# Output projection and layer norm of three row tiles placed among the last batch's attention, and linear value projections during the fourth tile's norm

## The diff under test

The last batch's attention, the four output projections, their norms and the eight key and value projections are put in another order on every engine. The three weight blocks get tensors of their own, and all low parts of them come from GpSimd. The copies of the last batch's transposed probabilities all go to ScalarE (half of them were VectorE's). The banks in PSUM of the output projections, the transposes and projections 0 to 7 are chosen anew. Cut to its core:

```diff
-        def qkv_cols(part):
-            if part < 4:
-                return slice(0, KT), slice(D + P * part, D + P * (part + 1))
-            if part < 8:
-                return slice(part - 4, part - 3), slice(2 * D, 3 * D)
-            return slice(0, KT), slice(P * (part - 8), P * (part - 7))
+        def qkv_weights(i):
+            if i < 4:
+                return w_qkv[:, i, 2 * D:3 * D], wlv_hi[:, i, :], wlv_lo[:, i, :]
+            raw, hi, lo = (D, wlk_hi, wlk_lo) if i < 8 else (0, wlq_hi, wlq_lo)
+            cols = slice(P * (i % 4), P * (i % 4 + 1))
+            return w_qkv[:, :, raw + cols.start:raw + cols.stop], hi[:, :, cols], lo[:, :, cols]
+        QKV_ORDER = (4, 5, 6, 0, 1, 2, 3, 7, 8, 9, 10, 11)
+        QKV_AT = {n: i + 1 for i, n in enumerate(QKV_ORDER)}
...
-        LN_BANK, RES_BANK = (2, 4), (0, 0)
+        LN_BANK, RES_BANK = 2, ((7, 0, 1, 7), (0, 1, 2, 3))
...
-            return n % 4 if n < 8 else n - 4
+            return n if n < 8 else n - 4
         def qkv_count(n, who):
-            return sum(who in by for by in QKV_BY[:n + 1])
+            return sum(who in QKV_BY[m] for m in QKV_ORDER[:QKV_AT[n]])
+        def rows_copied(b, ht, pr):
+            if b == B - 1:
+                return pT_done[0], (B - 1) * KT + 2 * ht + pr + 1
+            return pT_done[pr], b * KT + ht + 1
...
-            pool.wait_ge(xn_done, 2 * NT)
+            def weights_low(parts):
+                for i in parts:
+                    raw, hi, lo = qkv_weights(i)
+                    pool.wait_ge(qkv_hi_done, i + 1)
+                    pool.tensor_tensor(lo, raw, hi.bitcast(F32), ALU.subtract).then_inc(qkv_lo_done, 1)
+            weights_low(range(4))
+            pool.wait_ge(v_ps, B * NS)
             pool.memset(v_bd[:], 0.0).then_inc(vbd_zero, 1)
             pool.wait_ge(vbd_zero, 1)
             for par in range(2):
                 rows = slice(L * par, L * (par + 1))
                 pool.memset(v_bd[rows, :, :, par, HD:HD + 1], 1.0).then_inc(vbd_zero, 1)
             pool.wait_ge(vbd_zero, 3)
-            for part in range(4, 12):
-                tiles, cols = qkv_cols(part)
-                pool.wait_ge(qkv_hi_done, part + 1)
-                pool.tensor_tensor(wqkv_lo[:, tiles, cols], w_qkv[:, tiles, cols],
-                                   wqkv_hi[:, tiles, cols].bitcast(F32), ALU.subtract).then_inc(qkv_lo_pool, 1)
+            weights_low(range(4, 12))
...
-            probs_T_out(B - 1)
+            def last_probs_T_out(ht):
+                for pr in range(2):
+                    act.wait_ge(pT_ps, (B - 1) * PAIRS + 2 * ht + pr + 1)
+                    act.copy(probs_T[:, ht % 2, pr].rearrange("p s c -> p (s c)"), bank(TRANS[ht % 2][pr])).then_inc(pT_done[0], 1)
             def qkv_high(parts):
-                for part in parts:
-                    tiles, cols = qkv_cols(part)
-                    act.copy(wqkv_hi[:, tiles, cols], w_qkv[:, tiles, cols]).then_inc(qkv_hi_done, 1)
+                for i in parts:
+                    raw, hi, lo = qkv_weights(i)
+                    act.copy(hi, raw).then_inc(qkv_hi_done, 1)
             def heads_high(n, halves, ht):
-                act.wait_ge(qkv_ps, n + 1)
+                act.wait_ge(qkv_ps, QKV_AT[n])
                 for pr in range(2):
                     rows = slice(64 * pr, 64 * (pr + 1))
                     act.copy(halves[rows, ht, pr, :], ps[rows, qkv_bank(n), :]).then_inc(high_done, 1)
-            ln_std(1)
-            act.wait_ge(x_done, NT)
+            def values_out(n):
+                act.wait_ge(qkv_ps, QKV_AT[n])
+                act.wait_ge(vbd_zero, 3)
+                act.copy(v_bd[0:L, n - 4, :, 0, 0:HD],
+                         ps[0:L, qkv_bank(n), :].rearrange("p (h c) -> p h c", c=HD)).then_inc(qkv_act, 1)
             act.wait_ge(wqkv_in, 16)
             qkv_high(range(4))
-            xn_high(1)
+            ln_std(1, (0,))
+            last_probs_T_out(0)
+            ln_std(1, (1,))
+            last_probs_T_out(1)
+            ln_std(1, (2,))
+            last_probs_T_out(2)
+            last_probs_T_out(3)
+            for t in range(NT - 1):
+                xn_high_linear(t)
+            act.wait_ge(o_ps, B * KT)
             qkv_high(range(4, 8))
+            ln_std(1, (3,))
+            values_out(4)
+            values_out(5)
+            xn_high_linear(NT - 1)
+            values_out(6)
             for n in range(4):
                 heads_high(n, kl_halves, n)
                 qkv_high((8 + n,))
...
             for i in range(2):
                 act.activation(proj_hi[:, :, i, :], proj_twice[:], ACT.Identity,
                                scale=head_mask[:, i:i + 1]).then_inc(proj_hi_done, 1)
-            for n in range(4, 8):
-                act.wait_ge(qkv_ps, n + 1)
-                act.wait_ge(vbd_zero, 3)
-                act.copy(v_bd[0:L, n - 4, :, 0, 0:HD],
-                         ps[0:L, n % 4, :].rearrange("p (h c) -> p h c", c=HD)).then_inc(qkv_act, 1)
+            values_out(7)
...
-            def residual_ln(k, xn, ahead_of_last=None):
-                for t in range(NT):
-                    if ahead_of_last and t == NT - 1:
-                        ahead_of_last()
-                    dve.wait_ge(xbias_done, NT * (k - 1) + t + 1)
-                    dve.wait_ge(res_ps, NT * (k - 1) + t + 1)
-                    dve.tensor_tensor(x[:, t, :], bank(RES_BANK[k - 1] + t), x[:, t, :], ALU.add).then_inc(x_done, 1)
-                    dve.wait_ge(x_done, NT * (k - 1) + t + 1)
-                    ln_stats(t)
-                    ln_rows(k, t, xn)
+            def residual_ln(k, t, xn):
+                dve.wait_ge(xbias_done, NT * (k - 1) + t + 1)
+                dve.wait_ge(res_ps, NT * (k - 1) + t + 1)
+                dve.tensor_tensor(x[:, t, :], bank(RES_BANK[k - 1][t]), x[:, t, :], ALU.add).then_inc(x_done, 1)
+                dve.wait_ge(x_done, NT * (k - 1) + t + 1)
+                ln_stats(t)
+                ln_rows(k, t, xn)
...
+            def xn_low_linear(t):
+                toks = slice(P * t, P * (t + 1))
+                dve.wait_ge(xn_hi_done, KT + t + 1)
+                dve.tensor_tensor(xn_lo[:, :, toks], bank(t).rearrange("p (k c) -> p k c", k=KT),
+                                  xn_hi[:, :, toks].bitcast(F32), ALU.subtract).then_inc(xn_split, 1)
...
             step(B - 1, 1, more=False)
-            probs_T_out(B - 1)
+            for t in range(NT - 1):
+                residual_ln(1, t, xn_lin)
+            xn_low_linear(0)
             o_out(B - 1)
-            residual_ln(1, xn_lin)
...
+            def values_out(n):
+                dve.wait_ge(qkv_ps, QKV_AT[n])
+                dve.wait_ge(vbd_zero, 3)
+                dve.tensor_copy(v_bd[L:P, n - 4, :, 1, 0:HD],
+                                ps[L:P, qkv_bank(n), :].rearrange("p (h c) -> p h c", c=HD)).then_inc(qkv_dve, 1)
+            values_out(4)
+            values_out(5)
+            xn_low_linear(NT - 1)
+            values_out(6)
             for n in range(4):
-                if n < 3:
-                    qkv_low(n + 1)
                 heads_low(n, kl_halves, n)
+            values_out(7)
             for i in range(2):
                 dve.wait_ge(proj_hi_done, i + 1)
                 dve.scalar_tensor_tensor(out=proj_lo[:, :, i, :], in0=proj_twice[:], scalar=head_mask[:, i:i + 1],
                                          in1=proj_hi[:, :, i, :].bitcast(F32), op0=ALU.mult,
                                          op1=ALU.subtract).then_inc(proj_split, 1)
-            for n in range(4, 8):
...
+            def linear_transpose(t):
+                pe.wait_ge(xn_done, NT + t + 1)
+                pe.wait_ge(x_done, min(t + 2, NT - 1))
+                for dt in range(KT):
+                    ins = pe.transpose(ps[:, t, P * dt:P * (dt + 1)], xn_lin[:, t, P * dt:P * (dt + 1)], ident[:])
+                ins.then_inc(xnT_ps, 1)
...
+            def residual(k, t, rows_T, w, behind=None):
+                for dt in range(KT):
+                    if behind and dt == KT // 2:
+                        behind()
+                    ins = pe.matmul(bank(RES_BANK[k][t]), rows_T[:, dt, P * t:P * (t + 1)], w[:, dt, :],
+                                    start=(dt == 0), stop=(dt == KT - 1))
+                ins.then_inc(res_ps, 1)
+            def cross_residual(t):
+                pe.wait_ge(o_done, 2 * (t + 1))
+                residual(0, t, o_T, w_o)
+            pe.wait_ge(wo_in, 16)
+            pe.wait_ge(exp_done, B * PAIRS)
+            cross_residual(0)
+            pe.wait_ge(v_done, B * NS)
+            cross_residual(1)
             probs_transpose(B - 1, 0)
             probs_transpose(B - 1, 1)
-            attention(B - 1)
-            def residual(k, rows_T, w, behind=None):
-                for t in range(NT):
-                    for dt in range(KT):
-                        if behind and t == NT - 1 and dt == KT // 2:
```

(127 more changed lines are left out.)

## The computation

```python
def _L0_xattn_ref(q, k, v, Wq, bq, Wk, bk, Wv, bv, Wo, bo):
    ...
    scores = jnp.einsum('blhe,bshe->bhls', qh, kh)
    attn = jax.nn.softmax(scale * scores, axis=-1)
    out = jnp.einsum('bhls,bshd->blhd', attn, vh)
    out = out.reshape(b, n, H * HD)
    return out @ Wo + bo

def _L0_attn_ref(x, w_qkv, proj_matrix, w_out, b_out):
    ...
    qkv = x @ w_qkv
    q, k, v = jnp.split(qkv, 3, axis=-1)
    ...
    q_proj = _elu1(jnp.einsum('bhnd,hdf->bhnf', q, proj_matrix))
    k_proj = _elu1(jnp.einsum('bhnd,hdf->bhnf', k, proj_matrix))
    ...

x = x + _L0_xattn_ref(_layernorm(x, axis=-1), ctx_1024, ctx_1024, ...)
x = x + _L0_attn_ref(_layernorm(x, axis=-1), L0_attn_w_qkv, ...)
x = x + _L0_ffn_ref(_layernorm(x, axis=-1), ...)
```

## Baseline

| what | before |
|---|---|
| median of 3 runs | 676.51 us (675.69 to 678.16) |
| profiled execution, its own time | 676.6 us |
| profiled execution, its span | 674.8 us |
| TensorE (PE) busy | 642.3 us, 95% of the span |
| VectorE (DVE) busy | 320.0 us, 47% |
| ScalarE (ACT) busy | 252.5 us, 37% |
| GpSimd (POOL) busy | 32.0 us, 5% |
| share of the chain that ended last: PE / DVE / DMA / ACT | 77% / 9% / 5% / 4% |

### One profiled run, no edit

One profiled execution on the slowest core, in us unless ns is written; L12 is line 12 of the kernel. 1 busy time (PEld: TensorE's weight loads), 2 busy tenths in 40 slices (PEclk: granted clock), 3 DMA queues, 4 the chain that ended last, 5 costly groups with the idle time before them and its releaser, 6 DMA issues.

```text
span 674.8 us, 10391 instructions
## 1 busy us (share of the span) xinstructions
PE 642.3 (95%) x4216; PEld 417.1 (62%) x4216; DVE 320.0 (47%) x654; ACT 252.5 (37%) x482; POOL 32.0 (5%) x34
## 2 busy tenths in 40 slices
PE   6989999999999999979998997999999999999997
PEld 5767777787878777458896655454444444443433
DVE  5965635445362526665778786323132232223213
ACT  4645635454454436064776233111211202121110
POOL 0300000000000000085000000000000000000000
PEclk9999999999999999979999998999999999999999
DMA  8211010110430000031109641989999999999972
GB/s 308 82 63 64 1 64 9 55 62 2 172 142 1 1 2 1 1 109 53 77 1 413 269 192 61 409 314 422 371 417 410 406 412 403 386 384 393 372 302 74
DMA packets 14347, 129.55 MB, mean 192 GB/s; under 512 B 2720, under 2 KB 2848, under 8 KB 6240
## 3 DMA queue, kind: packets, MB, share of 16 engines
q1 hardware_dynamic: 12576, 127.15, 48.3%
q10 hardware_dynamic: 1728, 1.77, 0.8%
HBM read 125.90 MB, written 1.05 MB: 188 GB/s over the span
## 4 chain that ended last, share of the span: by engine, by line
PE 77%; DVE 9%; DMA 5%; ACT 4%; ACTq 2%; issue 2%; SPq 1%; DVEq 0%
PE ps L1160 22%; PE ps L1428 14%; PE ps L1465 7%; PE ps L1438 5%; PE ps L1343 5%; PE ps L1230 4%; DMA w_u<-in_wu 4%; PE ps L1478 3%; PE ps L1307 3%; PE ps L1206 3%; PE ps L1241 2%; PE ps L1271 2%; PE ps L1380 2%; ACTq L388 2%; PE ps L1392 1%
## 5 line engine op out<-in xcount | busy, mean ns | idle before, releaser
L1465 PE MATMUL ps<-w_d,hid_T 128*64 128x512 f32 x256 | 58.2, 596 | 1.1 <-issue 0.7
L1428 PE MATMUL ps<-w_u,x_slot 128*64 128x512 f32 x256 | 58.1, 595 | 0.8 <-DMA w_u<-in_wu 0.8
L1428 PE MATMUL ps<-w_g,x_slot 128*64 128x512 f32 x256 | 58.1, 595 | 0.8 <-ACT x_slot L740 0.8
L561 ACT ACTIVATE probs<-ps,neg_max 128x512 f32<-128x512 f32 x64 | 43.4, 687 | 39.1 <-DVE neg_max L856 39.1
L836 DVE COPY probs_T<-ps 128x512 f32<-128x512 f32 x32 | 22.1, 692 | 68.7 <-PE ps L1230 68.7
L702 ACT ACTIVATE hid<-ps 128x512 f32<-128x512 f32 x24 | 14.3, 597 | 102.6 <-PE ps L1428 76.8
L1160 PE MATMUL ps<-wv_hi,ctx_hi 128*128 128x512 f32 x128 | 51.6, 403 | 0.3 <-ACT v_s L542 0.3
L1160 PE MATMUL ps<-wv_lo,ctx_hi 128*128 128x512 f32 x128 | 50.0, 390 | 0.0
L1160 PE MATMUL ps<-wv_hi,ctx_lo 128*128 128x512 f32 x128 | 49.8, 389 | 0.0
L856 DVE TENSOR_REDUCE neg_max<-ps 128x1 f32<-128x512 f32 x64 | 39.8, 684 | 18.4 <-PE ps L1206 18.3
L1029 DVE TENSOR_TENSOR hid<-hid,ps 128x512 f32<-128x512 f32 x24 | 16.5, 687 | 65.2 <-PE ps L1428 35.6
(11 more groups left out here) (237 smaller groups left out, 1191.2 us busy)
## 6 DMA issues: line engine op xcount, KB each, us to landing
w_u<-in_wu SPq DMA_DIRECT2D x16, 2048.0 KB, 15.9
w_d<-in_wd SPq DMA_DIRECT2D x16, 2048.0 KB, 12.1
w_g<-in_wg SPq DMA_DIRECT2D x16, 2048.0 KB, 13.2
ctx_raw<-in_ctx SPq DMA_DIRECT2D x7, 1024.0 KB, 4.8
w_qkv<-in_wqkv SPq DMA_DIRECT2D x1, 3072.0 KB, 15.2
ws_g<-in_wsg SPq DMA_DIRECT2D x1, 2048.0 KB, 7.9
ws_u<-in_wsu SPq DMA_DIRECT2D x1, 2048.0 KB, 7.8
ws_d<-in_wsd SPq DMA_DIRECT2D x1, 2048.0 KB, 21.2
```

What stands on the lines that cost most here:

```text
L561: act.activation(probs[:, p, :], bank(SCORE[p]), ACT.Exp, bias=neg_max[:, p:p + 1], scale=1.0, accum_out=row_sum[:, p:p + 1]).then_inc(exp ...
L1428: ins = pe.matmul(ps[64 * fh:64 * (fh + 1), dst, :], x_slot[:, e, dt, :], weights[e % 2][:, dt, BANK * fh:BANK * (fh + 1)], start=(dt == 0 ...
L1465: ins = pe.matmul(ps[64 * fh:64 * (fh + 1), 6 + side(n), :], hid_T[:, side(n), j, 64 * fh:64 * (fh + 1)], w_d[e % 2][:, KT * fh + j, :], s ...
```

## A guess before measuring

TensorE was taken to bound the stretch, its only losses being waits and a fallen clock. Removing 8.3 us and adding 1.9 us of new waits gave a net gain of 6.4 us, so 670.0 us, range 667.6 to 673.2 us.

## On the chip

New time over old: 0.9953, so close to no change.

| what | before | changed |
|---|---|---|
| median | 676.51 us (8 runs: seven of 675.09 to 678.16, one of 1653.87) | 672.96 us (8 runs, 672.01 to 674.93) |
| ratio to before | | 0.9953, 95% interval 0.9939 to 0.9967 |
| profiled execution, its own time | 676.6 us | 672.65 us |
| profiled execution, its span | 674.8 us | 669.5 us |
| TensorE busy | 642.3 us | 638.5 us |

The kernel became 0.47% faster, 3.2 us by the ratio (2.2 to 4.1); the run of 1653.87 us, for which nothing here shows a reason, is left out of the ratio. 6.4 us were forecast. The time is inside the forecast's range (667.6 to 673.2 us), but near its upper end, and the gain is half of the one forecast.

A forecast was written before the change was run, and what follows sets the result against it.

The forecast's parts named there:

- five losses of 8.3 us: TensorE, first output projection to fourth key projection: waits of 0.55, 2.33, 1.29 and 1.10 us, plus about 3.0 us of fallen clock.
- The change moves work and adds next to none: Last batch's attention: three output projections cover VectorE's norms of tiles 0 to 2; value projections 4 and 5 cover the fourth.
- two waits come in: New TensorE waits: about 0.3 us before the fourth output projection, 1.6 us before the features; 1.9 us together.
- The price of 1.84 us: Before the features: length taken for each of two VectorE operations making the low projection matrix, ending 4.4 us after value projections.
- The sum: Whole stretch: 8.3 us of losses removed less 1.9 us of new waits, a net gain of 6.4 us.
- the rest moves forward as a whole: Behind the stretch: work bound by TensorE, loads released by its own progress, so the 6.4 us gain carries through.
- The way to a slower kernel: Both new waits drop the clock, 3.0 us each; ScalarE delays attention 2 us; copies 0.5 us: 678.6 us; slower: chance 0.03.

## Afterwards

### Why the prediction was wrong in size

The kernel became 3.2 us faster, since losses of TensorE of some 8.3 us went, three waits for VectorE and a spell at a low clock above all; the forecast was a net gain of 6.4 us. "The stretch" is here the time from TensorE's first work behind the last batch's value projections to its first feature product: 56.27 us before, 52.13 us after the change.

The main cause of what is missing: the change moved a GpSimd memset of 5.26 us (it clears the block-diagonal value tensor) from behind the fourth tile's norm to the middle of the first tile's. There it held up one VectorE instruction, the TENSOR_SCALAR that writes the normalised rows: 5.03 us in place of 0.55 us. VectorE was 4.5 us late from then on; ScalarE's square root waited for it, the copies of the probabilities stood behind the root, and TensorE waited 2.07 us and then 0.32 us more for them. A second, smaller cause is of the same kind: GpSimd's additions of a bias lengthened the two VectorE operations before the features from 1.28 us each to 2.28 and 2.04 us.

Point by point:

- **That five losses of 8.3 us go (four waits of TensorE, 5.3 us, and 3.0 us of a fallen clock): right.** The three waits for the fourth norm, the low rows and a low weight are not there after the change, that for the attention output is 0.21 us, and the first 24 matmuls of the linear projections took 5.55 us in place of 8.61 us. With the memset held back until the third tile was normalised, and the low projection matrix made ahead of the key heads, the stretch was 9.1 us shorter than before. That is the 8.3 us, some 0.4 us of waits inside the attention that the sum had left out, less the 0.21 us that stays, and some 0.6 us more that no row accounts for.
- **"The change moves work and adds next to none ... so VectorE normalises tiles 0 to 2 beneath them": this step failed.** It took each engine's moved work at the length that it had before and asked only if TensorE's work covers it. The memset was in the diff, and the trace of before had its length, but GpSimd was off the path and has no term in the sum. With only the memset held back until the third tile was normalised, the instruction took 0.55 us, both waits were gone, and the stretch took 49.58 us in place of 52.13 us. By time it shows in a kernel that also makes the projection matrix early: with the memset late as well, the ratio to the kernel before fell from 0.9932 (0.991 to 0.9954) to 0.9888 (0.9869 to 0.9908), some 3.0 us.
- **That two waits come in, 0.3 us of the fourth output projection for the attention output and 1.6 us of the first feature product for the low projection matrix: right in kind, the second too small.** They were 0.21 and 2.27 us. The price of 1.84 us for each of the two operations that make the matrix was a mean of 1376 and 2312 ns, so it held contention already. With GpSimd's bias additions held back, each took 1.28 us, and the wait was 0.51 us; the forecast's own arithmetic with 1.28 us (a copy of 0.69 us and the two operations, less the 2.78 us of a query projection) gives 0.47 us.
- **The sum.** 8.3 + 0.4 us removed, 0.2 + 2.3 + 2.4 us added: 3.8 us, and the profiles show 4.1 us, at the upper edge of the 3.2 us (2.2 to 4.1) of the runs. The step that failed is worth 2.4 us of waits, the price of the matrix 0.7 us.
- **That the rest moves forward as a whole: right.** From the first feature product to the end it is 354.95 us before and 354.86 us after.
- **The way to a slower kernel (waits that drop the clock, ScalarE holding the attention up by 2 us): half of it came.** ScalarE did hold the attention up by 2.07 us. The granted clock stayed at 1.00 in this stretch of the changed kernel's profile, but in that of the kernel with only the projection matrix early it fell to 0.55 right behind this same wait, and 16 transposes took 3.47 us in place of 1.97 us. Two of the eight runs of the changed kernel had a mean granted clock of 0.990 and 0.992 and took 674.93 and 674.47 us; the other six had 0.995 to 0.997 and took 672.01 to 674.22 us. Where in those two runs it fell isn't shown.

That the queue order on ScalarE was to blame instead was tried: with ScalarE's second pair of copies put ahead of the second tile's root, the kernel was slower than the changed one (ratio to the kernel before 0.9985, 0.9969 to 1.0, against 0.9953; stretch 53.53 us). The wait moved to the third pair of copies, 1.70 us, and the granted clock fell to 0.79 behind it.

The Trainium skill, "SBUF — State Buffer", section "Who interferes with whom", says that VectorE and GpSimd share one pair of SBUF ports as a lock, that a `tensor_scalar` in a two-port mode loses against any GpSimd instruction that started first, and that an instruction with two SBUF inputs contends only with a GpSimd instruction that reads SBUF. The traces agree. The TENSOR_SCALAR (one tensor as input, in SBUF; no row tells its mode) began 0.5 us after a memset and took until 0.3 us after its end. In the kernel before, a TENSOR_TENSOR with two SBUF inputs kept its 0.68 us beside the same memset (at 292.17 us). Another, which began 0.1 us after a GpSimd TENSOR_TENSOR, took 1.75 us (at 301.28 us), and TensorE waited 1.10 us for it. A third began 0.06 us ahead of one (at 298.15 us) and kept 0.69 us, while the one of GpSimd took 1.78 us in place of 1.29 us. The page also says that the lock is held for the whole instruction. Here four memsets of at most 1.39 us without a gap stretched the TENSOR_SCALAR to 5.12 us, past the ends of all four, and the measurement decides.

### What to carry to other kernels

When a change moves work of GpSimd, however far off the path, look at which VectorE instructions will run beside it. A long memset belongs where VectorE waits anyway, or beside instructions that a trace shows it leaves alone: here one that reads PSUM and SBUF kept its 0.69 us and one with two inputs in SBUF its 0.68 us. Take the price of a VectorE instruction from its least duration and ask what ran beside the greatest: a mean of two can hide a contention that the new order makes worse. And where one engine's queue mixes work for two paths, as the roots and the copies here, a delay on one path crosses to the other there.

### What the runs showed of the hardware

- One VectorE TENSOR_SCALAR (128x512 f32, SBUF to SBUF) took 5.03 us beside a GpSimd memset of 5.26 us, and 0.55 us without. Four memsets in a row in its place, each 1.37 to 1.39 us, stretched it to 5.12 us.
- The slowing goes both ways: GpSimd's four bias additions took 6.98 us beside the two VectorE operations (two SBUF inputs each) in the changed kernel, and 5.02 us where these came earlier. The two operations took 4.24 us beside the additions and 2.48 us without.
- After the same 2.07 us wait, TensorE ran on at full clock in the profile of the changed kernel (16 transposes in 1.97 us) and at a fallen one in the profile of the kernel with the matrix early (3.47 us). The granted clock before it was 1.00 in both, and behind it 1.00 in the one and 0.55 in the other. What decides isn't shown.
